# Two plain pairs in place of three, and new lists for ScalarE and VectorE between them and the seven-product steps

## What was changed

Pair 3 of gate moves from the plain pairs to the seven-product pairs, so the first step of seven products is pair 3's and lies between the groups of plain pair 2. The lists of ScalarE and VectorE beside it are written anew. The differences of up's pairs 4 and 5 move from the hand-written part into step 4, that of pair 6 into step 5, and so on (`ABSORBED`: step to pair, in a first and a second place of the step). The order of the banks in `AB_BANKS` and the waits for them are fitted to this, and the store of pair 2 of up into slot 3 also waits for the sums of pair 3. The values that are computed stay the same.

```diff
--- before.py
+++ after.py
@@ -42,7 +42,7 @@
 
 
 
-    CLASSIC = [1, 2, 3]
+    CLASSIC = [1, 2]
     SEVEN = [q for q in range(1, 2 * PAIRS) if q not in CLASSIC]
 
 
@@ -57,7 +57,7 @@
     BLOCKS = 14
 
 
-    ABSORBED = ({5: 7, 6: 8, 7: 9, 8: 10, 9: 11, 10: 12, 11: 13}, {})
+    ABSORBED = ({4: 4, 5: 6, 6: 7, 7: 8, 8: 10, 9: 11, 10: 12, 11: 13}, {4: 5, 7: 9})
 
     W1_CHUNKS = [(u * UNIT, PAIR) for u in range(0, TILES - 2, 2)] + [
         ((TILES - 2) * UNIT, UNIT),
@@ -125,7 +125,7 @@
         BASE_BANKS = [0, 4]
         SIGN_BANKS = [2, 0]
 
-        AB_BANKS = [0, 2, 4]
+        AB_BANKS = [0, 4, 2]
         C_BANKS = [6, 7]
         LAST = [AB_BANKS[(len(SEVEN) - 1 - i) % 3] for i in range(3)]
         LAST_C = [C_BANKS[(len(SEVEN) - 1 - i) % 2] for i in range(2)]
@@ -300,6 +300,7 @@
                     sp.wait_ge(plain_low_ready, 1)
                 elif r == 2:
                     sp.wait_ge(plain_low_ready, 2)
+                    sp.wait_ge(sums_ready, 3)
                 else:
                     sp.wait_ge(sign_done, r - 2)
                     sp.wait_ge(abs_done, r - 2)
@@ -466,7 +467,7 @@
                 if i == 0:
                     pe.wait_ge(early_gate_ready, 2)
                 elif i < 3:
-                    pe.wait_ge(classic_drained, 2 * len(CLASSIC))
+                    pe.wait_ge(classic_drained, 2 * len(CLASSIC) + i - 2)
                 elif i - 3 < GATE_SEVEN:
                     pe.wait_ge(gate_drained, i - 2)
                 else:
@@ -589,9 +590,7 @@
             early_base(1)
             early_sign(1)
             first_pair()
-            for group in range(4):
-                classic(2, group)
-            classic(3, 0)
+            classic(2, 0)
             first_step(SEVEN[0])
             for q in SEVEN[1:]:
                 step(q)
@@ -628,6 +627,8 @@
 
             def t_high(i, first):
                 act.wait_ge(t_added, i + 1)
+                if first == B12:
+                    act.wait_ge(classic_summed, 4 * len(CLASSIC))
                 nc.scalar.copy(y_high[:, first:first + 2, :], t_full(i)).then_inc(t_high_ready, 1)
 
             def early_high(u):
@@ -791,64 +792,53 @@
             w1_signs(2)
             early_silu(0)
             plain_high(2)
-            abs_of_diff(0)
             t_high(0, T1)
+            w1_signs(3)
             classic_silu(1, 0)
-            w1_signs(3)
+            plain_high(3)
             early_silu(1)
             t_high(1, T2)
-            plain_high(3)
+            sums_high(3)
             classic_silu(1, 1)
+            t_high(2, T3)
 
 
             w1_signs(4)
-            t_high(2, T3)
+            abs_of_diff(0)
+            fork(3)
+            plain_high(4)
             signs(1)
             abs_of_diff(1)
-            plain_high(4)
+            act.wait_ge(t_low_ready, 1)
+            act.wait_ge(t_added, 2)
             classic_silu(2, 0)
+            w1_signs(5)
+            keep_p5(3)
+            signs(2)
             sums_high(4)
-            signs(2)
+            keep_u2(3)
+            classic_silu(2, 1)
+            t_high(3, T4)
             abs_of_diff(2)
-
-
-            act.wait_ge(t_low_ready, 1)
-            classic_silu(2, 1)
-            w1_signs(5)
+            w1_signs(6)
             signs(3)
-            abs_of_diff(3)
-            fork(4)
-            plain_high(5)
-            signs(4)
-            abs_of_diff(4)
-            keep_p5(4)
-            w1_signs(6)
-            signs(5)
-            abs_of_diff(5)
-            act.wait_ge(t_low_ready, 2)
-            act.wait_ge(t_added, 4)
-            classic_silu(3, 0)
-            sums_high(5)
-            keep_u2(4)
-            signs(6)
-            abs_of_diff(6)
 
             first, second = ABSORBED
             for q in SEVEN[1:]:
                 if q == SEVEN[1]:
-                    act.wait_ge(t_low_ready, 3)
-                    classic_silu(3, 1)
+                    fork(q)
+                    plain_high(q + 1)
+                    abs_of_diff(3)
                 elif q - 2 < PAIRS:
                     silu_straight(q - 2)
-                fork(q)
-                plain_high(q + 1)
+                if q > SEVEN[1]:
+                    fork(q)
+                    plain_high(q + 1)
                 if q in first:
                     signs(first[q])
                 keep_p5(q)
                 if q + 1 in SEVEN:
                     sums_high(q + 1)
-                if q == SEVEN[1]:
-                    t_high(3, T4)
                 if q - 1 < PAIRS:
                     silu_crossed(q - 1)
                 if q == SEVEN[-1]:
@@ -1112,31 +1102,24 @@
             t_add(1)
             early_gate(1)
             plain_low(2)
+            full(3)
+            t_low(0, T1)
             t_add(2)
-            full(3)
-
-
+            sums(3)
+            plain_low(3)
+
+
+            sums_low(3)
             absorb(1)
-            t_low(0, T1)
-            plain_low(3)
+            full(4)
             t_low(1, T2)
-            full(4)
-            absorb(2)
             sums(4)
             plain_low(4)
             t_low(2, T3)
-
-
+            absorb(2)
+            t_add(3)
+            sums_low(4)
             absorb(3)
-            sums_low(4)
-            full(5)
-            t_add(3)
-            absorb(4)
-            sums(5)
-            plain_low(5)
-            absorb(5)
-            absorb(6)
-            sums_low(5)
 
             first, second = ABSORBED
             for q in SEVEN[1:]:
@@ -1146,17 +1129,18 @@
                     full(q + 1)
                 if q in first:
                     absorb(first[q])
+                if q == SEVEN[1]:
+                    t_low(3, T4)
+                    c22(q - 1)
                 if boundary:
                     c22(q - 1)
                     coefficient(q // PAIRS + 1, PAIRS)
                     full(q + 1)
                 if q + 1 in SEVEN:
                     sums(q + 1)
-                if not boundary:
+                if not boundary and q > SEVEN[1]:
                     c22(q - 1)
                 plain_low(q + 1)
-                if q == SEVEN[1]:
-                    t_low(3, T4)
                 if q - 1 >= PAIRS:
                     times_crossed(q - 1)
                 if q + 1 in SEVEN:
```

## What the kernel has to compute

```python
W1, W2, W3 = (base + mean(abs(w - base)) * sign(w - base) for each (w, base))
h0   = einsum('bct,bcd->bdt', x, weights[condition])      # 32 x 32 x 512: 1024 tokens of 512
gate = einsum('bsh,ih->bsi', h0, W1)                      # i: 1792
up   = einsum('bsh,ih->bsi', h0, W3)
out  = x + einsum('bsi,hi->bsh', silu(gate) * up, W2)
```

## Where the time went without the edit

| | |
|---|---|
| time, median of 3 | 253.83 us (253.4 to 254.56) |
| the profiled execution | 253.43 us, span 251.7 us |
| busy: PE, PEld, DVE, ACT | 240.6 (96%), 199.9 (79%), 173.9 (69%), 133.9 (53%) |
| matmuls | 1102 |
| chain that ended last | PE 73%, ACT 9%, DVE 9%, DMA 5%, issue 3% |
| DMA | 36.11 MB, mean 143 GB/s |

### Its profile

The page is one execution under the profiler, slowest core; times in us unless marked ns, Lnnn a source line. Parts: engine busy times, 40 slices in busy tenths (PEclk is TensorE's granted clock), DMA queues, the critical chain, the costliest instruction groups (busy, mean ns, idle before and its releaser), DMA issues.

```text
span 251.7 us, 2921 instructions
## 1 busy us (share of the span) xinstructions
PE 240.6 (96%) x1102; PEld 199.9 (79%) x1102; DVE 173.9 (69%) x208; ACT 133.9 (53%) x184; POOL 1.2 (0%) x5
## 2 busy tenths in 40 slices
PE   8989999999974899999999999999999999999994
PEld 8988888887853678888888888888888888888883
DVE  4899789659858358969999998686971635423053
ACT  5299988965995756977547544190242331313000
POOL 1000000000000000000000000000000000000000
PEclk9999999999998999999999999999999999999999
DMA  6999800466796330562472022020031380000044
GB/s 195 408 410 404 295 0 20 152 247 253 255 309 272 102 148 20 233 249 62 189 252 57 30 85 86 0 83 0 19 97 53 104 313 3 0 0 0 0 165 171
DMA packets 12190, 36.11 MB, mean 143 GB/s; under 512 B 1296, under 2 KB 1808, under 8 KB 12176
## 3 DMA queue, kind: packets, MB, share of 16 engines
q1 hardware_dynamic: 12176, 35.92, 40.0%
HBM read 33.82 MB, written 2.10 MB: 143 GB/s over the span
## 4 chain that ended last, share of the span: by engine, by line
PE 73%; ACT 9%; DVE 9%; DMA 5%; issue 3%; SPq 0%; DVEq 0%; ACTq 0%
PE psum L449 12%; PE psum L453 12%; PE psum L451 12%; PE psum L544 10%; PE psum L543 10%; PE psum L545 10%; DMA ring<-in_m 4%; DVE scratch L1071 2%; PE psum L382 2%; PE psum L384 1%; PE psum L383 1%; ACT ring L673 1%; ACT sign L669 1%; ACT y_high L617 1%; PE psum L410 1%
## 5 line engine op out<-in xcount | busy, mean ns | idle before, releaser
L543 PE MATMUL psum<-w_high,y_high 128*128 128x512 f32 x112 | 43.6, 389 | 0.0
L544 PE MATMUL psum<-w_low,y_high 128*128 128x512 f32 x112 | 43.6, 389 | 0.0
L545 PE MATMUL psum<-w_high,y_low 128*128 128x512 f32 x112 | 43.6, 389 | 0.0
L1040 DVE TENSOR_TENSOR y_low<-hidden,y_high 128x1024 fp32r<-128x1024 f32 x14 | 17.0, 1222 | 25.5 <-ACT y_high L739 25.3
L739 ACT CAST y_high<-hidden 128x1024 fp32r<-128x1024 f32 x14 | 14.7, 1054 | 35.0 <-PE psum L545 35.0
L449 PE MATMUL psum<-y_high,w_high 128*128 128x512 f32 x80 | 31.8, 397 | 0.0
L451 PE MATMUL psum<-y_low,w_high 128*128 128x512 f32 x80 | 31.4, 393 | 0.0
L453 PE MATMUL psum<-y_high,w_low 128*128 128x512 f32 x80 | 31.4, 392 | 0.0
L449 PE MATMUL psum<-y_high,plain_w_high 128*128 128x512 f32 x60 | 23.9, 398 | 6.0 <-ACT hidden L703 4.7
L967 DVE SCALAR_TENSOR_TENSOR ring<-sign,coeff,ring 128x1024 f32<-128x1024 fp8e4 x19 | 24.3, 1278 | 1.1 <-ACT sign L656 1.1
L545 PEld LDWEIGHTS psum<-w_high,y_low 128*128 128x128 f32 x112 | 21.0, 188 | 4.4
(11 more groups left out here) (99 smaller groups left out, 400.2 us busy)
## 6 DMA issues: line engine op xcount, KB each, us to landing
ring<-in_m SPq DMA_DIRECT2D x34, 512.0 KB, 4.8
ring<-in_w SPq DMA_DIRECT2D x9, 512.0 KB, 4.5
hidden<-in_w SPq DMA_DIRECT2D x6, 512.0 KB, 13.1
scratch<-in_w SPq DMA_DIRECT2D x5, 512.0 KB, 4.5
hidden<-in_x SPq DMA_DIRECT2D x2, 1024.0 KB, 7.1
scratch<-in_x SPq DMA_DIRECT2D x1, 2048.0 KB, 9.8
out<-scratch SPq DMA_DIRECT2D x8, 256.0 KB, 2.0
hidden<-in_cond_w SPq DMA_DIRECT2D x1, 256.0 KB, 2.7
```

The lines of the kernel that those rows point to most:

```text
L543: nc.tensor.matmul(dst, h_high, w_high[:, w_set, m], start=start, stop=False)
L544: nc.tensor.matmul(dst, h_high, w_low[:, w_set, m], start=False, stop=False)
L545: return nc.tensor.matmul(dst, h_low, w_high[:, w_set, m], start=False, stop=stop)
L1040: nc.vector.tensor_tensor(h_part(y_low, u), hidden_of(u).rearrange("p (h t) -> p h t", h=2), h_part(y_high, u).bitcast(F32), ALU.subtract)\
```

## Expected

The prediction took TensorE, busy 96% of the span, to bound the kernel. It summed 8.1 us lost + 1.4 of matmuls - 0.8 of new waits = 8.7 us less, expecting 245.1 us, range 242.8 to 248.8.

## On the chip

Change in run time: -4.0%.

The changed kernel takes 243.94 us (243.92 to 244.17, 4 runs) beside 254.19 us for the kernel before (253.4 to 254.56, 4 runs): a ratio of 0.9603, with a 95% interval from 0.9576 to 0.963. The profiled executions took 243.93 and 253.43 us, with spans of 242.2 and 251.7 us, so the two traces differ by 9.5 us. It has 1096 matmuls for 1102.

A forecast was written before the change was run, and what follows sets the result against it.

The forecast's parts named there:

- 8.1 us of loss: From 72 to 94 us, 64 matmuls worth 13.9 us at full rate fill 22 us; about 8.1 us lost.
- signs and absolute sums ahead of it: First matmul of step 5 waits 4.7 us for plain pair 3's second activation, behind seven signs and absolute sums.
- hold once no wait is long: Granted clock, 0.83 for 8 us behind the long gap before, should hold because no gap is long.
- Six matmuls at 0.23 us: Pair 3 as a seven-product pair: 42 matmuls for 48, 1.4 us less.
- the sum: Whole kernel: 8.1 lost + 1.4 of matmuls - 0.8 of new waits = 8.7 us less.
- room for two of them in later steps: Two comparisons come in later steps, where VectorE has about 1 us to spare in 10.
- later steps keep their lists: Steps after the changed ones: their lists were to stay as before; no size given.
- 0.8 us for new waits: Kept product and copied bank of steps 4 and 5: new waits under 1 us in all, 0.8 taken off.
- step 6 was to start near 82.5 us: Layout of the new lists with the durations of before: step 6 starts near 82.5 instead of near 91.5 us.
- The way to the other side: Near 49 us: late sums of pair 3 idle TensorE some 5 us, clock falls, gain eaten: 255.5 us; slower 0.03.

## Review

### Why the prediction was right

The main cause of the measured 10.25 us (254.19 to 243.94) is that TensorE no longer waits for work that stood too late in ScalarE's list, and that its clock no longer falls behind such a wait. With the three plain pairs kept and nothing but the lists reordered the kernel took 245.88 us beside 253.63, so the order alone gives 7.75 us of the 9.69 that the changed kernel gains over the same 253.63. The changed kernel lies 1.94 us below the reordered one, with 6 matmuls less.

- **Where the time lay.** The prediction put 8.1 us of loss between 72 and 94 us, from 64 matmuls at 0.217 us each. Both figures are misread, because such a count takes in the matmuls that lie across an edge: only 62 start there, and at the full rate one starts every 0.227 us. That gives 7.9 us, so that the 8.1 came out nearly right because the two errors cancel, which is luck. The changed kernel starts 97 in the same stretch. The loss has two waits in it, of 4.7 us for the last plain activation and of 1.2 us for the low part of the last T block (the last sum of hidden blocks), and eight matmuls at 0.43 us instead of 0.23 behind the first (8 x 0.20 = 1.6 us). The remaining 0.4 us are that starts lie somewhat further apart around a wait than the wait itself accounts for (5.11 us between two starts at the wait of 4.7). Reordering alone removed all but 0.06 us of TensorE's idle time in these 22 us.
- **What held the activation.** The prediction put it on signs and absolute sums ahead of it in ScalarE's list. When only the last plain activation of the changed kernel was moved back behind such work, a wait of 4.1 us stood there again and the kernel took 249.68 us, 5.74 more. When the two activations of the last plain pair were moved forward in the kernel before, with the last T block left late, that wait vanished, but the one for this T block grew from 1.2 to 3.2 us and the kernel took 251.08 us. The gain thus needs both places in the list.
- **The clock.** The prediction had it hold once no wait is long. From 72 to 94 us the granted clock was 1.00 in all three windows; in the kernel before it had been 0.83 from 80 to 88 us. Every kernel with a wait of 3.2 us or more between 64 and 94 us also had a fall in the stretch of 8 us with or behind it: 0.79 with 3.2 us, 0.79 with 4.1 us, 0.67 behind 5.8 us, each from the level of 2.4 GHz towards that of 1.2, with matmuls of 0.43 us at the lower one. Behind the wait of 1.2 us in the kernel before the clock stayed at 1.00. The Trainium skill, "TensorE: Matmul & The Clock Gate", in "Part 1: The HAM clock gate", names these two levels and gives 426.7 ns between starts of 512 columns at the lower; by that, the trace agrees with its 0.43 us.
- **The exchanged pair.** Six matmuls at 0.23 us were 1.4 us in the sum. The measured 1.94 us against the reordered kernel hold that. The two profiled executions differ by 2.1 us: the 1.4, and 0.7 at 60 and 79 us, where starts of matmuls lie 0.8 us further apart than usual in the reordered kernel and 0.1 in the changed one.
- **The comparisons.** The prediction said that VectorE has room for two of them in later steps. It had, if barely (7.83 of 8 us busy from 72 to 80 us): no wait of TensorE arose. That later steps keep their lists, as the prediction also said, holds only from step 8 on: step 7 now takes the comparisons of pairs 8 and 9, where it took only that of 9. With the comparisons of pairs 4 and 5, their signs and their absolute sums put back in front of step 4 the kernel took 251.64 us, with a wait of 5.8 us. ScalarE's copy of a bank came 6.5 us later there: 5 us of signs and absolute sums ahead of it, and 1.5 us in which ScalarE stood for VectorE, which stood before data on their way.
- **The term that was mis-sized.** The sum took off 0.8 us for new waits at the kept product (ScalarE's copy of a product into a buffer) and the copied bank of steps 4 and 5, and came to 8.7 us; step 6 was to start near 82.5 us instead of 91.5. It started at 81.94 instead of 91.44, and the two profiled executions differ by 9.5 us. In place of 0.8 us of new waits the trace has one loose start, 0.34 us behind the one before it: 0.1 us. The layout was made with recorded durations, and ScalarE's instructions overlap by these: a sign of 1.05 us starts at 65.87 us and the next instruction at 66.81, after 0.94 us. Over the ten or so instructions of a step that is 1 us, the size of the waits that were feared; that this is why they were feared is argued, not shown. The 9.5 us are 7.9 of loss (that loose start already taken off), 1.4 of matmuls and 0.3 of a loose place at 60 us that the sum did not have, less 0.1 at the beginning, where the first matmul of the first pair starts at 16.93 us instead of 16.82. The rest of the measured 10.25 us lies in the kernel before, whose runs spread from 253.4 to 254.56 us and whose profiled one was at the low end.
- **The way to the other side** was that the sums of pair 3 come late and TensorE idles some 5 us near 49 us. From 40 to 56 us TensorE was busy for all 16 us, though closely: the low part of its plain weights was taken at 47.79 us, for 0.95 us, and the first product that needs it started at 49.09 us, 0.35 us behind its end.

### What to carry to other kernels

When the bound engine waits, look first at what stands ahead of its releaser in that engine's list: the same instructions in another order gave 7.75 of 9.69 us here, and an exchange that saves work gave under 2. Follow the queue of late work to its end before moving one piece, for the next late one takes over (4.7 us of wait became 3.2 elsewhere). Price a wait of several us with the slow matmuls behind it (1.6 us here), and give work that can come later, above all work that waits for a transfer, a place behind the work that TensorE is about to need. Count matmuls by their starts, since a window also counts those across its edges (46 for 44 here).

### What the runs showed of the hardware that was not expected

In the profiled executions the price of the clock behind a wait hardly followed the wait's length: 1.6 us behind 3.2 us (eight matmuls of about 0.43 us), 1.6 behind 4.7 (eight again), 1.5 behind 4.1 (five, and a first one of 0.76) and 1.6 behind 5.8. It isn't one price for every execution, though: with the two activations moved forward and the last T block left late, two runs with a mean granted clock of 0.992 took 250.35 and 250.43 us, and two with 0.986 took 251.73 and 251.74. The profile is of one of the shorter two. In the kernel before the two clocks sort the times less well (253.55 to 253.76 us at 0.993; 253.63, 254.05 and 254.56 at 0.986). The changed kernel, whose clock does not fall behind any wait, stayed within 0.25 us (243.92 to 244.17).

Neighbouring instructions of ScalarE start about 0.1 us before their predecessor's recorded end (62.01 + 1.03 = 63.04 against a start at 62.93). Durations laid end to end therefore overstate a full list of ScalarE by about a tenth here: 1.05 us where the next one starts after 0.94 or 0.95. The Trainium skill, "Perfetto Trace Analysis", in "DVE / Act Engine Instruction (TENSOR_ADD, Activation, etc)", says that the recorded end includes the acknowledged write, while the next instruction may begin its reads earlier; by that, the trace agrees with its overlap of 0.1 us.
